# Both ends of a two-layer network reordered, and the start of its attention

### What does this kernel compute?

```python
def _layernorm(x, axis=-1, eps=1e-05):
    m = jnp.mean(x, axis=axis, keepdims=True)
    v = jnp.var(x, axis=axis, keepdims=True)
    return (x - m) / jnp.sqrt(v + eps)
...
    x = L0_attn_x
    xn = _layernorm(x, axis=-1)
    s = _L0_attn_ref(xn, ...)            # convolution of 3 taps, linear attention with rotary q and k, gate, 4 dense experts
    g = _silu(_L0_ffn_ref(xn, ...))      # 16 experts, top 1, capacity 160
    x = x + s * g
    xn = _layernorm(x, axis=-1)
    s = _L1_attn_ref(xn, ...)            # causal softmax attention, 16 heads of 64, relative positions
    g = _silu(_L1_ffn_ref(xn, ...))      # sigmoid(r) * (relu(k)^2 W_v), with a shift by one position
    return x + s * g
```

### What does the change do?

At the start, a separate block that loaded the identity and set the ones goes: the four loads of x come first, then the identity. The layernorm statistics are made for the first 8 tiles, which are then normalised, and after that for the other 8. The weight `w1` and two vectors are loaded earlier, and the bounds taken from `w1` are spread over other places.

In attention's prologue `x` is turned one chunk further ahead, `low_x` runs one chunk ahead of the projections, the last tiles' statistics stand later, and there are 3 `spin` matmuls ahead of a chunk and not 6.

The gate's Silu, which stood at the end on ScalarE, becomes `gate / (1 + exp(-gate))`. Its 8 exponents of 256 columns go to ScalarE in pair 1, and 48 pieces (plus, inverse, times) go to VectorE in pairs 2 to 6, one to a quiet slot. The multiply and add of chunks 0 to 2 are done in the last pair, as is what chunk 3 can have before its last projection. The last chunk's sums, reciprocals, scaling, turn, projection, product, sum and store are done in two halves of two tiles. The second half's sums go to the row-score bank `A[0]`.

```diff
--- before.py
+++ after.py
...
 
         @block.sync
         def _(sp):
             for c in range(NC):
                 a = slice(TPC * c, TPC * (c + 1))
                 sp.dma_start(x_tok[:, a, :], dram["x"].rearrange("(n p) d -> p n d", p=P)[:, a, :]).then_inc(s_x[c], 16)
-            for dst, src in ((w_dw, "w_dw"), (w_sq, "w_sq")):
+            for dst, src in ((ident, "ident"), (w_dw, "w_dw"), (w_sq, "w_sq")):
...
             for dst, src in ((w_vrep, "w_vrep"), (sel, "sel0")):
                 sp.dma_start(dst[:], dram[src]).then_inc(s_rows, 16)
+            for name in FIRST_WEIGHTS:
+                sp.dma_start(t0[name][:], dram[name]).then_inc(s_rows, 16)
...
+            roots(0)
+            act.wait_ge(s_norm, 1)
             normal(0)
             normal(1)
             turned(0)
+            turned(1)
+            roots(1)
+            act.wait_ge(s_norm, 2)
             normal(2)
-            turned(1)
             normal(3)
 
...
 
+            dve.memset(keep["ones"][:], 1.0)
             step(dve.memset(U[:, 0:1], 1.0))
             dve.memset(last[:], 0.0).then_inc(s_last, 1)
-            for c in range(NC):
-                dve.wait_ge(s_x[c], 16)
-                for i in range(TPC * c, TPC * (c + 1)):
-                    ins = dve.bn_stats(stats[:, i, :], x_tok[:, i, :])
-            step(ins)
-            for i in range(NT):
-                ins = dve.bn_aggr(mv[:, i, :], stats[:, i, :])
-            step(ins)
-            dve.tensor_scalar(vare[:], mv[:, :, 1], EPS, None, ALU.add).then_inc(s_ln, 1)
-            dve.wait_ge(s_sqrt, 1)
-            step(dve.reciprocal(rstd[:], std[:]))
-            step(dve.tensor_tensor(newt[:], rstd[:], rstd[:], ALU.mult))
-            step(dve.tensor_tensor(newt[:], newt[:], vare[:], ALU.mult))
-            step(dve.tensor_scalar(newt[:], newt[:], -0.5, 1.5, ALU.mult, ALU.add))
-            step(dve.tensor_tensor(rstd[:], rstd[:], newt[:], ALU.mult))
-            dve.scalar_tensor_tensor(nmr[:], mv[:, :, 0], -1.0, rstd[:], ALU.mult, ALU.mult).then_inc(s_norm, 1)
+            def statistics_half(k):
+                r = slice(2 * TPC * k, 2 * TPC * (k + 1))
+                for c in (2 * k, 2 * k + 1):
+                    dve.wait_ge(s_x[c], 16)
+                    for i in range(TPC * c, TPC * (c + 1)):
+                        ins = dve.bn_stats(stats[:, i, :], x_tok[:, i, :])
+                step(ins)
+                for i in range(2 * TPC * k, 2 * TPC * (k + 1)):
+                    ins = dve.bn_aggr(mv[:, i, :], stats[:, i, :])
+                step(ins)
+                dve.tensor_scalar(vare[:, r], mv[:, r, 1], EPS, None, ALU.add).then_inc(s_ln, 1)
+                dve.wait_ge(s_sqrt, k + 1)
+                step(dve.reciprocal(rstd[:, r], std[:, r]))
...
+                dve.scalar_tensor_tensor(nmr[:, r], mv[:, r, 0], -1.0, rstd[:, r], ALU.mult, ALU.mult).then_inc(s_norm, 1)
+
...
+            statistics_half(0)
             normal(0, 2 * TPC)
...
+            statistics_half(1)
             normal(2 * TPC, NT)
...
+        FINISHED = {61: 0, 68: 1, 73: 3, 79: 2}
+        busy = {n for n in range(SLOTS) if plan[False][n]} | {JOIN_SLOT + 2 * k for k in range(len(JOINS))}
+        quiet = [n for n in range(10, SLOTS - 2) if not busy & {n - 1, n, n + 1}]
+        NEGATED = {SLOTS + n: k for k, n in enumerate(quiet[:2 * NC])}
+        SILU_OPS = [(c, op, k) for c in range(NC) for op, pieces in (("plus", 2), ("inverse", 8), ("times", 2)) for k in range(pieces)]
+        OPENED = dict(zip((SLOTS * p + n for p in range(2, PAIRS - 1) for n in quiet), SILU_OPS))
+        assert len(NEGATED) == 2 * NC and len(OPENED) == len(SILU_OPS)
+
...
             def values(h, c, j, n):
                 r = max(0, j - TPC * c)
+                halved = n >= ALL - TPC * NC
                 high = prob[:, n % PB, :].bitcast(BF16).rearrange("p (q e) -> p q e", e=2)
                 for s in range(r, TPC):
                     cs = slice((s - r) * P, (s - r + 1) * P)
                     at = s * (HS + 1)
-                    both, part = O[c % 2][:, at:at + HS + 1], O[c % 2][:, at:at + HS]
-                    pe.matmul(both, high[:, cs, 1], vh[h][:, j, 0:HS + 1], start=(j == 0 and s == 0), stop=False,
+                    sums = A[0] if halved and s >= HALF else O[c % 2]
+                    both, part = sums[:, at:at + HS + 1], sums[:, at:at + HS]
+                    pe.matmul(both, high[:, cs, 1], vh[h][:, j, 0:HS + 1], start=(j == 0 and (s == 0 or halved and s == HALF)), stop=False,
                               skip_group_check=True)
...
             turned_x(0)
+            turned_x(1)
             for c in range(NC):
-                if c + 1 < NC:
-                    turned_x(c + 1)
                 if c > 0:
-                    spin(6)
+                    spin(3)
                 for (kind, rel, c2, tok) in pro_items[3 * c:3 * c + 3]:
                     item(kind, rel, c2, tok, -1)
+                if c + 2 < NC:
+                    turned_x(c + 2)
...
@@ -2140,9 +2178,20 @@
                 for k in two:
                     if k >= DRAIN:
                         value_tile(*divmod(k - DRAIN, SLOTS))
-            for (kind, rel, c, tok) in fin_items:
-                item(kind, rel, c, (tok[0] - PER * (PAIRS - 1), tok[1], tok[2] - PER // 2 * (PAIRS - 1)), PAIRS - 1,
-                     turn_tok=(fin_items[0][3][0], fin_items[0][3][1], fin_items[0][3][2] - PER // 2 * (PAIRS - 1)))
+            for k in range(2):
+                _, b, used = fin_turn[k]
+                pe.wait_ge(s_free[b], used)
+                pe.wait_ge(s_otok, 2 * NC * PAIRS + 1 + k)
+                for i in range(HALF * k, HALF * (k + 1)):
+                    ins = pe.transpose(M[b][:, i * P:(i + 1) * P], otok[:, TPC * (NC - 1) + i, :], ident[:])
+                ins.then_inc(s_item, 1)
+            for k in range(2):
+                pe.wait_ge(s_free[fin_turn[k][1]], fin_turn[k][2] + 1)
+                _, b, used = fin_project[k]
+                pe.wait_ge(s_free[b], used)
+                for i in range(HALF * k, HALF * (k + 1)):
+                    ins = pe.matmul(M[b][:, i * P:(i + 1) * P], oT[:, i * P:(i + 1) * P], wo[:, PAIRS, :], start=True, stop=True)
+                ins.then_inc(s_item, 1)
 
...
             for c in range(NC):
                 if c + 1 < NC:
                     high_x(c + 1)
+                if c == 1:
+                    act.wait_ge(s_ln, 1)
+                    act.activation(std[:], vare[:], ACT.Sqrt).then_inc(s_sqrt, 1)
                 for (kind, rel, c2, tok) in pro_items[3 * c:3 * c + 3]:
                     item(kind, rel, c2, tok, -1, 0)
                 full_x(c)
-                if c == 0:
-                    act.wait_ge(s_ln, 1)
-                    act.activation(std[:], vare[:], ACT.Sqrt).then_inc(s_sqrt, 1)
...
+                if g == 2 * NC * PAIRS - 1:
+                    for k in range(2):
+                        act.wait_ge(s_rec, g + 1 + k)
+                        scaled_tiles(h, c, (O[c % 2], A[0])[k], HALF * k, HALF * (k + 1))
+                        _, b, _ = fin_turn[k]
+                        act.wait_ge(s_item, fin_turn[k][0] + 1)
+                        at = slice(HALF * k * P, HALF * (k + 1) * P)
+                        act.activation(oT[:, at], M[b][:, at], ACT.Copy).then_inc(s_free[b], 1)
+                    return
                 act.wait_ge(s_rec, g + 1)
-                for s in range(TPC):
+                scaled_tiles(h, c, O[c % 2], 0, TPC)
+
+            def scaled_tiles(h, c, sums, s0, s1):
+                for s in range(s0, s1):
                     ins = act.activation(otok[:, TPC * c + s, HS * h:HS * (h + 1)],
-                                         O[c % 2][:, s * (HS + 1):s * (HS + 1) + HS], ACT.Copy,
+                                         sums[:, s * (HS + 1):s * (HS + 1) + HS], ACT.Copy,
                                          scale=rsum[:, c % 2, s:s + 1])
                 ins.then_inc(s_otok, 1)
+
+            def negated(k):
+
+                if k == 0:
+                    act.wait_ge(s_gate, NC)
+                at = slice(k % 2 * (CW // 2), (k % 2 + 1) * (CW // 2))
+                g = gate[:, TPC * (k // 2):TPC * (k // 2 + 1), :].rearrange("p n d -> p (n d)")
+                act.activation(negated_exp[:, k // 2, at], g[:, at], ACT.Exp, scale=-1.0).then_inc(s_silu, 1)
...
-                if n == ALL:
-                    act.wait_ge(s_gate, NC)
-                    for c in range(NC):
-                        at = gate[:, TPC * c:TPC * (c + 1), :]
-                        act.activation(at, at, ACT.Silu).then_inc(s_silu, 1)
+                    if n in NEGATED:
+                        negated(NEGATED[n])
                 if n >= SCALE:
                     scaled(*divmod(n - SCALE, SLOTS))
-            kind, rel, c, tok = fin_items[0]
-            act.wait_ge(s_item, tok[0] + 1)
-            act.activation(oT[:], M[tok[1]][:], ACT.Copy).then_inc(s_free[tok[1]], 1)
...
```

(175 more changed lines are left out.)

27 lines of the change are left out of this document (17 added, 10 removed).

### Where does the old version spend its time?

One profiled execution on the slowest core, in us unless ns is written; L12 is line 12 of the kernel. 1 busy time (PEld: TensorE's weight loads), 2 busy tenths in 40 slices (PEclk: granted clock), 3 DMA queues, 4 the chain that ended last, 5 costly groups with the idle time before them and its releaser, 6 DMA issues.

```text
span 1187.9 us, 31498 instructions
## 1 busy us (share of the span) xinstructions
PE 1134.6 (96%) x11948; PEld 750.2 (63%) x11948; DVE 817.7 (69%) x2048; ACT 689.0 (58%) x1383; POOL 831.3 (70%) x1111
## 2 busy tenths in 40 slices
PE   5899999999979999999999999999999999999997
PEld 2344566687736666667666766665676666676665
DVE  4888788524766875786687578668668767866552
ACT  4444343456345666566666666666666665665665
POOL 1887322203354987978888798787889879788896
PEclk9999999999999999999999999999999999999999
DMA  8300010113035120301302032040222203023001
GB/s 315 136 1 1 1 46 18 55 45 105 12 82 123 24 46 20 82 19 30 86 15 46 20 81 46 3 91 10 47 51 51 46 20 77 6 46 79 5 3 37
DMA packets 74891, 60.19 MB, mean 51 GB/s; under 512 B 38962, under 2 KB 69298, under 8 KB 73652
## 3 DMA queue, kind: packets, MB, share of 16 engines
q1 hardware_dynamic: 73716, 56.08, 19.1%
q0 software_dynamic: 1024, 2.09, 0.6%
HBM read 19.76 MB, written 4.72 MB: 21 GB/s over the span
## 4 chain that ended last, share of the span: by engine, by line
PE 68%; ACT 2%; DVE 1%; issue 1%; DVEq 0%
PE S L2016 10%; PE S L2017 10%; PE S L2018 10%; PE A L2006 10%; PE O L2030 6%; PE O L2031 5%; PE O L2028 5%; PE M L1997 3%; PE M L1974 2%; PE M L1976 2%; PE M L1975 2%; PE M L1991 1%; PE M L1984 1%; PE M L1982 1%; PE M L1983 1%
## 5 line engine op out<-in xcount | busy, mean ns | idle before, releaser
L1758 POOL TENSOR_TENSOR plow<-prob 128x512 f16<-128x512 f32 (+3 forms) x640 | 588.8, 931 | 94.4 <-ACT prob L2234 70.6
L2234 ACT ACTIVATE prob<-S,keep_sigma 128x512 f32<-128x512 f32 (+3 forms) x640 | 395.7, 625 | 265.0 <-PE S L2018 262.0
L2335 DVE CUSTOM_DVE_ANT_0 junk<-A,mask_rows,part 128x512 bf16<-128x512 f32 (+3 forms) x384 | 249.0, 648 | 98.4 <-PE A L2006 77.7
L2028 PE MATMUL O<-V,prob 128*128 128x65 f16 x2176 | 232.8, 193 | 0.2 <-POOL plow L1758 0.2
L2030 PE MATMUL O<-V,prob 128*128 128x64 f16 x2176 | 232.7, 195 | 0.0
L2031 PE MATMUL O<-V,plow 128*128 128x65 f16 x2176 | 231.8, 192 | 0.0
L2016 PE MATMUL S<-rows 97*128 97x512 f16 (+3 forms) x640 | 223.3, 349 | 3.8 <-ACT prob L2234 3.4
L2017 PE MATMUL S<-rows 96*128 96x512 f16 (+3 forms) x640 | 222.5, 348 | 0.0
L2006 PE MATMUL A<-rows 96*128 96x512 f16 (+3 forms) x640 | 221.3, 346 | 1.3 <-DVE part L2335 1.0
L2018 PE MATMUL S<-rows 96*128 96x512 f16 (+3 forms) x640 | 220.9, 345 | 0.0
L2028 PEld LDWEIGHTS O<-V,prob 128*128 128x128 bf16 x2176 | 203.0, 97 | 23.6 <-POOL plow L1758 0.3
(11 more groups left out here) (390 smaller groups left out, 1842.3 us busy)
## 6 DMA issues: line engine op xcount, KB each, us to landing
rows<-stage_rows SPq DMA_DIRECT2D x64, 256.0 KB, 3.4
V<-stage_v SPq DMA_DIRECT2D x16, 516.0 KB, 4.5
W<-in_W SPq DMA_DIRECT2D x2, 2048.0 KB, 13.1
shifted<-turned SPq DMA_DIRECT2D x32, 128.0 KB, 2.3
rows<-stage_pos SPq DMA_DIRECT2D x64, 64.0 KB, 3.2
w<-in_w SPq DMA_DIRECT2D x2, 1024.0 KB, 11.3
xe_rows<-zero SPq DMA_DIRECT2D x1, 1280.0 KB, 6.0
ye_rows<-xe SPq DMA_DIRECT2D x5, 256.0 KB, 3.1
```

Of the source, the lines that this page charges most:

```text
L1758: pool.tensor_tensor(plow[:, k % PB, 0:w], full, full.bitcast(BF16).rearrange("p (q e) -> p q e", e=2)[:, :, 1], ALU.subtract).then_inc(s_ ...
L2028: pe.matmul(both, high[:, cs, 1], vh[h][:, j, 0:HS + 1], start=(j == 0 and s == 0), stop=False, skip_group_check=True)
L2234: act.activation(prob[:, k % PB, 0:w], S[k % 2][:, 0:w], ACT.Exp, scale=sigma[:, 2 * p + h:2 * p + h + 1]).then_inc(s_exp, 1)
L2335: dve.tensor_tensor_reduce(junk[:, g % 2, 0:w], A[g % 2][:, 0:w], add, -1.0, before, ALU.add, ALU.min, out).then_inc(s_max, 1)
```

### What were the times without the change?

| what | value |
|---|---|
| time, median of 3 (lowest, highest) | 1192.2 us (1190.03, 1194.26) |
| the profiled execution's own time, its span | 1189.68 us, 1187.9 us |
| busy TensorE, VectorE, ScalarE, GpSimd (share of the span) | 1134.6 us (96%), 817.7 us (69%), 689.0 us (58%), 831.3 us (70%) |
| 0 to 13 us: TensorE busy | 0.03 us |
| 30 to 60, 60 to 100 us: TensorE busy | 26.92 us, 39.34 us |
| 325 to 352 us (attention's prologue): TensorE, VectorE busy, granted clock | 18.72 us, 18.55 us, 0.94 |
| 380 to 1174 us (the pairs): TensorE, VectorE, ScalarE, GpSimd busy | 790.30 us, 553.07 us, 512.63 us, 671.99 us |
| 1174 to 1188 us (the end): TensorE, VectorE, ScalarE busy | 5.80 us, 6.82 us, 5.61 us |
| the first transfer of all, the identity: issued at | 0.81 us |
| statistics of the second 8 tiles of x; aggregation of all 16 tiles (VectorE) | 1.67 us; 1.17 us |
| reciprocal of the last sums, VectorE: starts at, takes | 1178.19 us, 0.18 us |
| reciprocal on VectorE of 128x16, of 128x4 | 0.25 us, 0.18 us |

### Did it help?

About level: a run takes 0.26% more time than it did.

The changed kernel takes 1195.2 us (median of 36 executions, 1193.69 to 1200.06). The kernel before takes 1192.34 us on the same chips (36 executions, 1189.91 to 1197.61). The ratio is 1.0026, with a 95% interval of 1.0018 to 1.0033, so the change costs 2.9 us where 9.6 us were to be won. The profiled execution of before lies at the low end of its kernel's times, so the two spans (1187.9 and 1192.4 us) differ by more than the medians do.

A forecast was written before the change was run, and what follows sets the result against it. TensorE was taken to bound the pairs, busy 790.30 of 794 us, with gains only at the ends and prologue. 4.2 + 2.0 + 4.1 - 0.7 = 9.6 us, from 1192.2 to 1182.6 us, range 1177.5 to 1188.0.

The forecast's parts named there:

- with the low half ahead I expect the next chunks closer together: Attention's prologue: a chunk's first projection waits for VectorE's low half, 1.72 us in the case shown; reordering saves 2 us.
- My worst case: Pairs: each of 56 pieces delays a score tile some 0.4 us; 22 us lost against 10 won, 1204 us.
- The start: Kernel's start: x first gains about 2.3 us, halved first statistics 1.67 and half of 1.17; 4.2 us counted.
- TensorE is nearly full from 30 to 100 us, so the shift should last: After the start: the 4.2 us won there should persist, since TensorE has little waiting from 30 to 100 us.
- The end: Kernel's end: gate work off ScalarE exposes 1.1 us, halving the last steps gives the rest; together 4.1 us saved.
- The pieces in the pairs: Pairs: 8 exponents and 48 VectorE pieces of about 0.5 us enter quiet slots; 0.7 us lost.

### Why was the prediction wrong?

**Main cause: VectorE makes the norms of chunk 3 too late for attention's prologue.** The changed kernel takes 2.9 us more than the one before (ratio 1.0026, 1.0018 to 1.0033) and not 9.6 us less, above all because of VectorE's new order. TensorE turns chunk 3 ahead of chunk 2's projections, as it did before. The turn reads norms which VectorE now reaches only after both low halves of chunk 1 (queries and keys) and five small operations, one of which alone took 1.17 us. TensorE waited 4.77 us there, and its granted clock was at the lower level (1.2 of 2.4 GHz) for the nine matmuls behind the wait, 0.43 us apart and not 0.21. A little earlier it waited 2.46 us for a sum that now stands behind the last statistics. With the statistics and norms alone put back where they had been, and the 3 matmuls that feed nothing ahead of each chunk kept, the two waits were 0.77 and 0.39 us, the clock full, and the kernel took 1187.7 us, 0.9953 of before (0.9936 to 0.9969): 7.5 us less than the changed kernel by the medians.

**The step that failed: "with the low half ahead I expect the next chunks closer together", 2 us saved.** The prologue got 5.7 us longer (51.2 to 56.8 us). The step counted what each chunk no longer waits for and put at nothing what the same reorder moves back, the last statistics and norms. I did not walk VectorE's new order against TensorE's unchanged one to find what now waits. The diff showed both. My worst case was looked for in the pairs. The size itself was right once that was mended: with the norms early the prologue took 49.3 us, 1.9 us less than before the change. TensorE's idle time was no shorter for it (4.8 us against 4.5); what went is the time of nine matmuls that feed nothing, about 0.22 us each. That they could go without longer waits fits the earlier low half, but a kernel with early norms and all its fillers was not run.

**Fewer fillers (the matmuls that feed nothing) were not the cause.** With 6 of them instead of 3, and nothing else altered, the wait was 4.77 us again and the time 1196.4 us (ratio 1.0024 to before, 1.0008 to 1.0039). They stand behind the wait. On the clock gate the Trainium skill (TensorE: Matmul & The Clock Gate, section "Part 1: The HAM clock gate") says that low speed is the resting state and that activity releases it. The trace agrees in that the clock was low behind the 4.77 us without work and full behind 0.77 us. The fall of the clock near 122 us, described at the end, came without such a wait.

**The start: 4.2 us counted as lasting, 0.1 us arrived.** x first and the halved statistics brought the first transposes from 12.97 to 9.90 us, 3.1 us, where they waited for `w_sq`. But the same change brought the maxima of `w1` forward. VectorE waited 1.98 us for that transfer at 21.88 us and spent 1.28 us on the first two maxima, and TensorE stood for 1.97 us; behind that the lead was 1.4 us. A stretch at the lower clock near 122 us cost another 1.7 us. My sum had looked at what the reorder removes from the start, not at what it brings there. "TensorE is nearly full from 30 to 100 us, so the shift should last" can hold of a kernel without the new wait.

With w1's work back at its old places, the norms early and two products moved, the attention began 5.6 us sooner than before the change and the kernel took 1180.3 us (ratio 0.991, 0.9884 to 0.9935). With the old start in that same kernel it took 1187.5 us (0.9953, 0.9937 to 0.997). So the start is worth 5 us by the ratios and 7 us by the medians when nothing blocks it, 1.7 of the 6.6 us between their traces being a clock that fell in the one and not in the other. The kernel with the norms early alone, at 1187.7 us, differs from the one of 1180.3 us by w1's work and by the two products moved. The products are worth 1.3 us in the traces, so most of the 5 us (by the ratios) to 7 us (by the medians) between the two kernels goes to w1's work as a whole. Moving only w1's bound and split back, with the maxima left early, did not bring the attention forward (first transposes at 329.5 us, against 328.9), though the kernel's median was 1192.7 us, 2.5 us below the changed kernel's. So the traces speak against bound and split, and that median leaves them open. The maxima were not moved alone, so their share is argued from the wait in the trace and not shown by a run of its own.

**The end: 4.1 us counted, 1.1 us measured.** The steps behind the last low half shrank by 3.2 us (10.5 to 7.3 us). Here the mechanism was right and the size 0.9 us high. 2.1 us were given back ahead of it. The products and sums of the finished chunks went from behind the pairs into their last slots, where GpSimd works almost without a pause and is the chain. With two of the four chunks moved away, GpSimd's last low half came 1.3 us sooner, counted from the first exponent (798.1 against 799.4 us, three traces and four). What causes the other 0.8 us is not shown. I had put VectorE's room at 553 of 794 us busy, and had not asked which engine its operations disturb. The Trainium skill (SBUF — State Buffer, section "SBUF: two separate sides") says that a VectorE operation with two SBUF inputs and a GpSimd operation that reads SBUF exclude each other for a whole instruction. The trace agrees for the sums: 1.41 us against 0.69 with one input in PSUM and 0.69 with GpSimd idle, and GpSimd 1.48 against 1.04. The products, also with two SBUF inputs, took only 0.69 to 0.97 us.

**The pieces in the pairs: 0.7 us counted, 0.0 measured.** Two projections, one in pair 0 and one in pair 7, are 759.78 us apart, against 759.77 before the change. A reciprocal of 64 columns took 0.55 us (estimated at 0.5). The strongest way to be slower, 22 us lost there, did not come about. Over the pairs GpSimd is busy for 672 of 794 us, so it has pauses that can absorb a longer operation; from 1166 us to its last low half it has almost none. That these pauses are the reason is argued, not shown.

**The sum.** Between the two traces the changed kernel is 4.5 us longer, and 9.6 us less were forecast. Of these 14.1 us the prologue holds 7.7, the start 4.1 and the end 3.0, and 0.7 us come back from the pairs.

### What carries over to other kernels?

When work is moved earlier on one engine, list everything that this pushes back in that engine's order, and ask which other engine's next instruction reads it. Here the low halves went ahead, the norms went back, and TensorE, whose order had not changed, stood for them. Check too that a rewritten loop really changes an order: the turn of x only seemed to move. A load brought forward for an operation brought forward has to be landed by then, behind all loads ahead of it. Where a saving of a few us vanishes, put back the suspected pieces one at a time and follow landmarks in the traces. Without the waits found in this way the kernel took 0.9% less than before, where 0.8% was forecast. That the two are so close is partly luck, since the start gave more than was counted and the end less.

### What did the hardware show that was not expected?

The clock fell in a stretch where TensorE's record has no pause. In the changed kernel it was busy for all 14 us from 118 to 132 us, and yet the granted clock was 0.63 and 0.52 in two windows of 2 us. 32 matmuls with 16 columns each had gone shortly ahead, from 118.07 to 121.7 us. The same stretch was affected in four of the eight traces, and at full clock in the others with the same matmuls, so what decides it stays open. The other place was more regular. In four of the five traces where TensorE had waited 2 to 3.7 us near 22 us, the clock was at its lower level in a part of the stretch from 24 to 30 us, at a cost of 1.7 us (granted clock 0.83 over 20 to 30 us). In the three traces without that wait it was not.

A VectorE product of only 4 columns, from SBUF alone, took 1.17 us beside a GpSimd operation, where it takes 0.16 us alone. It ended at 342.99 us, and the GpSimd operation that had begun just ahead of it at 342.97 us. In the kernel with the norms early the same product took 0.50 us and ended at 341.35 us, the GpSimd operation beside it at 341.33 us. So it paid for what was left of the other engine's instruction, and a tiny operation can pay more than its own length many times over.
